# First weight set accumulated in PSUM under its LoRA product, x's second half in one load, half lots, one hold of GpSimd

**Profiler page.** One profiled execution on the slowest core, in us unless ns is written; L12 is line 12 of the kernel. 1 busy time (PEld: TensorE's weight loads), 2 busy tenths in 40 slices (PEclk: granted clock), 3 DMA queues, 4 the chain that ended last, 5 costly groups with the idle time before them and its releaser, 6 DMA issues.

```text
span 264.2 us, 3639 instructions
## 1 busy us (share of the span) xinstructions
PE 260.6 (99%) x1158; PEld 211.9 (80%) x1158; DVE 173.5 (66%) x287; ACT 175.3 (66%) x281; POOL 165.3 (63%) x198
## 2 busy tenths in 40 slices
PE   8999999999999999999999999999999999999995
PEld 2778888888888788888888888888888888888884
DVE  0783767385997936657594866657856567665665
ACT  2757464558725289888986887676777676775650
POOL 2256998966768978797539999456366366331100
PEclk9999999999999999999999999999999999999999
DMA  6997120201032112201202112202202205000004
GB/s 183 344 373 242 42 79 0 84 1 40 0 124 79 33 46 83 79 16 65 83 0 75 23 65 79 81 0 81 73 9 79 72 10 200 0 0 2 0 1 159
DMA packets 11379, 19.86 MB, mean 75 GB/s; under 512 B 2016, under 2 KB 2400, under 8 KB 11232
## 3 DMA queue, kind: packets, MB, share of 16 engines
q1 hardware_dynamic: 10784, 18.71, 21.6%
q10 hardware_dynamic: 576, 0.92, 1.1%
HBM read 17.53 MB, written 2.10 MB: 74 GB/s over the span
## 4 chain that ended last, share of the span: by engine, by line
PE 99%; DVE 0%; issue 0%
PE hid_ps L776 14%; PE hid_ps L780 14%; PE hid_ps L777 14%; PE out_ps L776 12%; PE out_ps L780 12%; PE out_ps L777 12%; PE out_ps L785 4%; PE out_ps L786 4%; PE out_ps L789 4%; PE hid_ps L1024 3%; PE hid_ps L822 2%; PE hid_ps L786 1%; PE hid_ps L785 1%; PE hid_ps L789 1%; PE hid_ps L973 1%; PE hid_ps L963 1%
## 5 line engine op out<-in xcount | busy, mean ns | idle before, releaser
L422 POOL TENSOR_TENSOR up_lo<-up_raw,up_hi 128x512 fp32r<-128x512 f32 x42 | 54.4, 1316 | 30.1 <-ACT up_hi L590 28.4
L622 ACT ACTIVATE hid_ps<-hid_ps,bias_sb 128x512 f32<-128x512 f32 x64 | 42.2, 659 | 29.1 <-DVE hid_ps L1151 18.0
L776 PE MATMUL hid_ps<-act_hi,up_hi 128*128 128x512 f32 x157 | 61.4, 391 | 0.0
L777 PE MATMUL hid_ps<-act_lo,up_hi 128*128 128x512 f32 x157 | 61.2, 390 | 0.0
L1125 DVE SCALAR_TENSOR_TENSOR hid_lo<-hid_ps,mix,hid_hi 128x512 fp32r<-128x512 f32 x64 | 47.9, 748 | 20.2 <-ACT hid_hi L636 19.7
L780 PE MATMUL hid_ps<-act_hi,up_lo 128*128 128x512 f32 x157 | 61.1, 389 | 0.0
L776 PE MATMUL out_ps<-hid_hi,down_hi 128*128 128x512 f32 x144 | 56.2, 390 | 0.0
L777 PE MATMUL out_ps<-hid_lo,down_hi 128*128 128x512 f32 x144 | 56.1, 389 | 0.0
L780 PE MATMUL out_ps<-hid_hi,down_lo 128*128 128x512 f32 x144 | 56.0, 389 | 0.0
L428 POOL TENSOR_TENSOR down_lo<-down_raw,down_hi 128x512 fp32r<-128x512 f32 x24 | 31.9, 1330 | 33.7 <-ACT down_hi L600 33.7
L636 ACT ACTIVATE hid_hi<-hid_ps,mix 128x512 fp32r<-128x512 f32 x64 | 44.1, 689 | 4.7
(11 more groups left out here) (110 smaller groups left out, 333.2 us busy)
## 6 DMA issues: line engine op xcount, KB each, us to landing
up_raw<-in_w SPq DMA_DIRECT2D x16, 256.0 KB, 2.8
down_raw<-in_w SPq DMA_DIRECT2D x16, 256.0 KB, 2.6
lora_raw<-in_lora SPq DMA_DIRECT2D x10, 256.0 KB, 5.6
down_raw<-in_woT SPq DMA_DIRECT2D x8, 256.0 KB, 3.6
up_raw<-in_wiT SPq DMA_DIRECT2D x7, 256.0 KB, 4.8
outT<-x_sb SPq DMA_DIRECT2D x6, 256.0 KB, 3.2
x_sb<-in_x1T SPq DMA_DIRECT2D x1, 1024.0 KB, 8.7
x_sb<-in_x0bT SPq DMA_DIRECT2D x2, 256.0 KB, 5.3
```

Source lines behind the costliest of these rows:

```text
L422: ins = eng.tensor_tensor(up_lo[:, n, cols], up_raw[:, n, cols], f32(up_hi[:, n, cols]), ALU.subtract)
L622: eng.activation(hid_ps[:, j, :], hid_ps[:, j, :], ACT.Gelu, bias=bias_sb[:, b, k, f:f + 1])\
L776: eng.matmul(out, w_h, a_h, start=start, stop=False, skip_group_check=onto)
L777: eng.matmul(out, w_h, a_l, start=False, stop=False, skip_group_check=onto)
```

**Timings so far.**

| what | value |
|---|---|
| median of 3 runs | 266.3 us (266.06 to 266.89) |
| the profiled execution | 266.01 us, span 264.2 us |
| TensorE matmul (PE) busy | 260.6 us, 99% |
| TensorE weight load (PEld) busy | 211.9 us, 80% |
| VectorE (DVE) busy | 173.5 us, 66% |
| ScalarE (ACT) busy | 175.3 us, 66% |
| GpSimd (POOL) busy | 165.3 us, 63% |
| chain that ended last | PE 99% |
| DMA share of 16 engines, 8 to 14 us and 14 to 20 us | 1.05 and 1.00 |
| DMA share, 26 to 60 us | 0.13 |
| the 13 fillers | 0.78 to 6.47 us |
| LoRA product of set 0 on PE | 6.40 to 7.11 us |
| the four fillers behind it | from 7.05, 1.05 us |

**Computes.**

```python
def cond(x, expert, wi, wo, ...):          # D = 256, F = 1024, rank 16 + 16, ALPHA = 2
    hidden = x @ wi.T
    hidden += ALPHA * (x @ common_wi_a.T) @ common_wi_b.T
    hidden += ALPHA * (x @ experts_wi_a[expert].T) @ experts_wi_b[expert].T
    hidden = relu(hidden)
    ...                                    # the same form with wo and its LoRA factors
x = x + ffn(cond(x, itok, ...))            # ffn: gelu experts, the top two by mean logits
```

**Patch.**

- Two of the fillers write the two PSUM banks that will hold the LoRA product of set 0 and signal `s_open`. ScalarE then copies the raw weights of set 0, divided by ALPHA, into these banks (`up0_under`), and the LoRA product is accumulated on top. `merge0` is gone: `up0_high` and `up0_low` read PSUM, times ALPHA.
- x's second half of tokens is loaded by one DMA of 512 KB in place of two of 256 KB, and one semaphore covers both.
- Lots 0 and 2 of sequence 0, of which only one half is used, are loaded in half.
- GpSimd waits for VectorE's low parts of lot 1 before its first `up_low`.
- Three fillers in place of four stand behind the LoRA product.
- Lot 3 is handled earlier on ScalarE and VectorE: ahead of the hidden tile 2.

```diff
...
@@ -248,6 +248,10 @@
 
             return {(0, 0): [0], (0, 2): [1]}.get((b, lot), [0, 1])
 
+        def made_of(b, lot):
+            made = parts(b, lot)
+            return slice(lot * LOT + made[0] * SW, lot * LOT + (made[-1] + 1) * SW)
+
 
         LORA_HI = [(0, 1), (0, 0), (0, 3), (0, 2)] + [lot for q in sorted(LORA_HI_AT) for lot in LORA_HI_AT[q]]
 
@@ -266,6 +270,10 @@
 
 
         FIRST_COLS = [slice(0, P), slice(P, SW), slice(SW, 2 * SW)]
+
+        def first_product(cols):
+            kd = cols.start // SW
+            return out_ps[:, kd, cols.start - kd * SW:cols.stop - kd * SW]
 
         def load_x0(eng, kd):
             eng.dma_start(x_sb[:, 0, 0, kd, :], x0T[kd, :, :]).then_inc(s_x0[kd], 16)
@@ -317,7 +325,7 @@
             def load_lora(b, lot, e):
                 if b:
                     eng.wait_ge(s_llo[0][lot], len(parts(0, lot)))
-                cols = block(lot, LOT)
+                cols = made_of(b, lot)
                 eng.dma_start(lora_raw[:, cols], lora[bass.ds(e, 1), :, cols].rearrange("e r c -> (e r) c"))\
                    .then_inc(s_lora[b][lot], 16)
 
@@ -336,8 +344,7 @@
             eng.dma_start(first_rows[:, :], early[bass.ds(e, 1), :, :].rearrange("e r c -> (e r) c"))\
                .then_inc(s_first_rows, 16)
             load_x0(eng, 1)
-            for kd in range(KD):
-                eng.dma_start(x_sb[:, 0, 1, kd, :], x0bT[kd, :, :]).then_inc(s_x0b[kd], 16)
+            eng.dma_start(x_sb[:, 0, 1, :, :], x0bT[:, :, :]).then_inc(s_x0b, 16)
             load_up(eng, 1)
             load_lora(0, 1, e)
             load_lora(0, 0, e)
@@ -478,6 +485,8 @@
 
             x0_low(eng, 0, 0)
             x0_low(eng, 1, 1)
+
+            eng.wait_ge(s_llo[0][1], 2)
             up_low(1)
             after((s_up_lo, 1))
             lora_low(0, 0)
@@ -562,22 +571,30 @@
                 eng.activation(act_hi[:, 0, kd * NT, :], x_sb[:, 0, 0, kd, :], ACT.Copy).then_inc(s_x0hi, 1)
 
             def x0b_high(kd):
-                eng.wait_ge(s_x0b[kd], 16)
+                eng.wait_ge(s_x0b, 16)
                 eng.activation(act_hi[:, 0, kd * NT + 1, :], x_sb[:, 0, 1, kd, :], ACT.Copy).then_inc(s_x0hi, 1)
 
             def lora_high(b, lot):
                 made = parts(b, lot)
                 to = slice(lot_at(b, lot) + made[0] * SW, lot_at(b, lot) + (made[-1] + 1) * SW)
-                raw = slice(lot * LOT + made[0] * SW, lot * LOT + (made[-1] + 1) * SW)
+                raw = made_of(b, lot)
                 eng.wait_ge(s_lora[b][lot], 16)
                 if b and lot >= 2:
                     eng.wait_ge(s_prod, product_count("d", lot - 1))
                 eng.activation(lora_st[:, to], lora_raw[0:LR, raw], ACT.Copy).then_inc(s_lhi, 1)
 
+            def up0_under():
+
+                eng.wait_ge(s_open, 1)
+                eng.wait_ge(s_up_raw[0], 16)
+                eng.activation(out_ps[:, 0:KD, 0:SW], up_raw[:, 0, 0:KD * SW].rearrange("p (k c) -> p k c", c=SW),
+                               ACT.Copy, scale=1.0 / ALPHA).then_inc(s_under, 1)
+
             def up0_high(n):
-                eng.wait_ge(s_merge0, n + 1)
+                if n == 0:
+                    eng.wait_ge(s_prod0, 1)
                 cols = FIRST_COLS[n]
-                eng.activation(up_hi[:, 0, cols], up_raw[:, 0, cols], ACT.Copy).then_inc(s_up0hi, 1)
+                eng.activation(up_hi[:, 0, cols], first_product(cols), ACT.Copy, scale=ALPHA).then_inc(s_up0hi, 1)
 
             def up_high(q):
                 n = q % NU
@@ -685,6 +702,7 @@
             load_x0(eng, 0)
             load_up(eng, 0)
             x0_high(0)
+            up0_under()
             up0_high(0)
             up0_high(1)
             x0_high(1)
@@ -696,10 +714,10 @@
             up_high(1)
             hid_high(0, 1)
             lora_high(0, 0)
+            lora_high(0, 3)
             hid_high(0, 2)
+            down_high(0)
             hid_high(0, 3)
-            down_high(0)
-            lora_high(0, 3)
             lora_high(0, 2)
             for q in range(1, NSET):
                 if seven(q):
@@ -904,7 +922,7 @@
             def out_free(q, j):
                 g, t = GROUP_FIRST.index(q), tiles(q)[j][1]
                 if g == 0:
-                    eng.wait_ge(s_merge0, len(FIRST_COLS))
+                    eng.wait_ge(s_up0lo, KD)
                     eng.wait_ge(s_merge, product_count("d", 0))
                 elif g <= NB:
                     eng.wait_ge(s_y, NT * KD * (g - 1) + KD * (t + 1))
@@ -945,11 +963,13 @@
             def first_up_factors():
 
 
+
                 eng.wait_ge(s_first_rows, 16)
+                eng.wait_ge(s_under, 1)
                 for n in range(4):
                     rows = block(n, G)
                     ins = eng.matmul(out_ps[:, n, 0:SW], first_rows[rows, 0:P], first_rows[rows, P:P + SW],
-                                     start=True, stop=True)
+                                     start=(n >= KD), stop=True, skip_group_check=(n < KD))
                     if n == 1:
                         ins.then_inc(s_prod0, 1)
                 ins.then_inc(s_prod, 1)
@@ -1023,9 +1043,13 @@
                 for _ in range(count):
                     eng.matmul(hid_ps[:, 0, :], filler[:, 0:P], filler, start=True, stop=True)
 
-            warm_up(WARM_UP)
+
+            for kd in range(KD):
+                ins = eng.matmul(out_ps[:, kd, :], filler[:, 0:P], filler, start=True, stop=True)
+            ins.then_inc(s_open, 1)
+            warm_up(WARM_UP - KD)
             first_up_factors()
-            warm_up(4)
+            warm_up(3)
             first_half()
             second_half()
             eng.wait_ge(s_merge, product_count("u", 1))
@@ -1082,21 +1106,11 @@
                 for n in parts(b, lot):
                     lora_lo(eng, b, lot, n)
 
-            def merge0(n):
-                if n == 0:
-                    eng.wait_ge(s_up_raw[0], 16)
-                    eng.wait_ge(s_prod0, 1)
-                cols = FIRST_COLS[n]
-                kd = cols.start // SW
-                eng.scalar_tensor_tensor(out=up_raw[:, 0, cols],
-                                         in0=out_ps[:, kd, cols.start - kd * SW:cols.stop - kd * SW], scalar=ALPHA,
-                                         in1=up_raw[:, 0, cols], op0=ALU.mult, op1=ALU.add).then_inc(s_merge0, 1)
-
             def up0_low(kd):
                 eng.wait_ge(s_up0hi, kd + 2)
                 cols = block(kd, SW)
-                eng.tensor_tensor(up_lo[:, 0, cols], up_raw[:, 0, cols], f32(up_hi[:, 0, cols]),
-                                  ALU.subtract).then_inc(s_up0lo, 1)
+                eng.scalar_tensor_tensor(out=up_lo[:, 0, cols], in0=first_product(cols), scalar=ALPHA,
+                                         in1=f32(up_hi[:, 0, cols]), op0=ALU.mult, op1=ALU.subtract).then_inc(s_up0lo, 1)
 
             def in_shape(w, product):
 
@@ -1230,9 +1244,6 @@
             eng.memset(y_sb[:, 0, 0:P], 0.0).then_inc(s_zero, 1)
             eng.wait_ge(s_zero, 1)
             eng.tensor_scalar(ones[:, :], y_sb[:, 0, 0:P], 0.0, 1.0, ALU.mult, ALU.add).then_inc(s_ones, 1)
-            merge0(0)
-            merge0(1)
-            merge0(2)
             up0_low(0)
             x0_low(eng, 1, 0)
             up0_low(1)
@@ -1242,9 +1253,9 @@
             lora_low(0, 1)
             hid_low(0, 1)
             merge_down(0, out_ps[:, 3, :])
+            lora_low(0, 3)
             hid_low(0, 2)
             hid_low(0, 3)
-            lora_low(0, 3)
             for q in range(1, N_COND):
                 if seven(q):
                     second_sum(q)
@@ -1387,7 +1398,7 @@
     arrays = {
         "ids": a["itok_B_0_7"].reshape(1, NB),
         "x0T": by_partition[0, :, 0].swapaxes(0, 1),
-        "x0bT": by_partition[0, :, 1].swapaxes(0, 1),
+        "x0bT": by_partition[0, :, 1],
         "x1T": by_partition[1],
         "wiT": up_sets(t(a["L0_cond_wi"])),
         "woT": down_sets(t(a["L0_cond_wo"])),
```

More of the change, by code:

```diff
@@ L182, in build @@
         s_x0 = [sem(f"s_x0{kd}") for kd in range(KD)]
-        s_x0b = [sem(f"s_x0b{kd}") for kd in range(KD)]
-        s_x1 = sem("s_x1")
+        s_x0b, s_x1 = sem("s_x0b"), sem("s_x1")
         s_first_rows = sem("s_first_rows")
@@ L203, in build @@
                              "s_last"))
-        s_up0lo, s_merge0, s_tok = sem("s_up0lo"), sem("s_merge0"), sem("s_tok")
+        s_up0lo, s_under, s_tok = sem("s_up0lo"), sem("s_under"), sem("s_tok")
+        s_open = sem("s_open")
         s_read = sem("s_read")
```

**Forecast.** The prediction took TensorE to bound the kernel, busy for 99% of the span. Its terms summed as 0.25 - 0.15 + 0.25 = 0.35 us, so 266.3 becomes 265.9 us, range 265.2 to 266.8 us.

**After the run.** The edit hardly moved the run time (-0.3%).

The changed kernel takes 265.42 us (median of 22 runs, 264.55 to 266.01), the kernel before 266.23 us in the same comparison (22 runs, 265.06 to 266.89). The ratio is 0.997, 95% interval 0.996 to 0.998: 0.8 us faster, about twice the 0.35 us that was forecast. The profiled execution took 265.44 us, with a span of 263.6 us against 264.2 us.

What follows compares the result with a forecast made beforehand.

Steps and rivals of the forecast that it cites:

- TensorE bounds the kernel: Whole kernel: TensorE is busy for 99% of the span; the change acts only in the first 20 us.
- Without the merge, the start was to gain 0.25 us: First real matmul, at 8.01: ScalarE reads PSUM directly, rounding comes 0.33 us earlier, fillers allow about 0.25 us.
- I charge 0.15 us for both: Loss from roundings awaiting x's whole second half, wanted near 10.6, and GpSimd's held subtraction ending near 14.5: 0.15 us.
- Lot 3, moved forward, was to gain 0.25 us: Near 18 us: VectorE's lot 3 subtractions before the hidden ones end TensorE's 0.49 us idle time, gaining 0.25 us.
- the outcome given 0.65: Whole kernel time: within 0.3% of the kernel before, chance 0.65.
- the one given 0.25: Whole kernel time: faster than the kernel before by over 0.3%, chance 0.25.

**Why the prediction missed half of the gain.**

The main cause of the measured gain is the hold of GpSimd: the changed kernel gains nothing that can be seen without it. With that single wait taken out it took 265.99 us, a ratio of 1.0001 (0.9985 to 1.0017) to the kernel before; with it, 265.42 us and 0.997. Within the changed kernel it is worth 0.57 us by the medians, where 0.81 us were measured in all. How it works is shown by the two traces. VectorE's two small subtractions for LoRA lot 1 (32 partitions by 256) take 0.86 us together when GpSimd is held, and 1.84 us when GpSimd's subtraction of the up weights starts 0.17 us after them. TensorE needs their result for the LoRA product of the first down set, and waits 0.76 us for it. Held, GpSimd is late for its own reader: TensorE's weight load waits 0.31 us there, and the matmuls lose 0.16 us.

The Trainium skill states the rule behind this, on the page "SBUF — State Buffer", section "Who interferes with whom": a VectorE instruction with two inputs in SBUF contends with a GpSimd instruction that reads SBUF, and the order of issue decides which of the two is blocked. The trace agrees: the second subtraction, started behind GpSimd's, took 1,396 ns in place of 418 ns and ended 0.3 us behind it. VectorE's `hid_lo` subtraction, whose one input lies in PSUM, kept its 0.69 us beside GpSimd's subtraction in the changed kernel:

```profile
12.96 0.69 DVE L1139 SCALAR_TENSOR_TENSOR hid_lo<-hid_ps,hid_hi 128x512 fp32r<-128x512 f32 x1
13.01 1.30 POOL L429 TENSOR_TENSOR up_lo<-up_raw,up_hi 128x512 fp32r<-128x512 f32 x1 [1.00 <-ACT lora_st L584]
```

Point by point:

- TensorE bounds the kernel, and what comes after the first 20 us moves as a block: right. In all eight profiles, of the kernel before, the changed kernel and six variants, the span is 245.9 to 246.1 us longer than the start of the LoRA product of up set 2, which came anywhere from 17.44 to 18.57 us.
- Without the merge, the start was to gain 0.25 us. The mechanism was right and the size too low at the place where it acts: from the LoRA product to the first real matmul it is 1.17 us, not 1.61 us. In the times it is not seen: with the merge put back into the changed kernel, the time was 265.51 us, though in that trace the way from the LoRA product of set 0 to that of up set 2 was 0.42 us longer (12.05 against 11.63 us). A likely reason, argued and not shown, is that x's second half lands at its own time, so that an execution whose fillers end early must wait for it; in these two traces that wait cost only 0.2 and 0.1 us. With the single load ScalarE could start on it at 9.0 to 9.7 us in four profiles; with two loads and no merge it started at 7.6 and 8.2 us in two.
- The step that failed is "I charge 0.15 us for both", the single load and the hold. Its direct costs were too low: the matmuls lost about 0.1 us at x's second half and 0.16 us at the held GpSimd's result. Above all the hold was set against the wrong alternative, as mere delay. The profile of before has GpSimd's subtraction at 12.75, when VectorE's second subtraction was already running, so VectorE lost nothing there, and GpSimd took 1.45 us in place of 1.30 us:

```profile
12.19 0.86 DVE L244 TENSOR_TENSOR lora_st<-lora_raw,lora_st 32x256 fp32r<-32x256 f32 x2
...
12.75 1.45 POOL L422 TENSOR_TENSOR up_lo<-up_raw,up_hi 128x512 fp32r<-128x512 f32 x1 [0.58 <-ACT up_hi L590]
```

In the changed kernel without the hold, GpSimd starts at 12.33, ahead of that second subtraction. One profile was taken for the rule, and a few tenths of a microsecond decide which engine blocks which. The sign was there: for lot 3 the same two subtractions took 2.03 us in the profile of before, not 0.86 us, having started beside a GpSimd subtraction that ran from 15.59 to 16.89. The prediction used that row only for the order of lot 3.
- Lot 3, moved forward, was to gain 0.25 us. In the trace it did (0.45 us in place of 0.71 us in front of its product), but with the old order put back the kernel took 265.22 us, not more. Here the term was too high; it has no effect that these times can show.
- The total, 265.42 us, was in the range, and 0.35 us was forecast where 0.81 us came. That it fell inside is partly luck: two terms that the times do not show, and one with the wrong sign that was the largest. The measured gain of 0.30% stands at the very border between the outcome given 0.65 and the one given 0.25.

What stays open is how the gain divides. The hold alone in the kernel before gave 265.62 us against 266.01 us (ratio 0.9982, 0.9964 to 1.0000). That would mean that the kernel before meets the same collision at lot 1 in some of its executions. Its one profile has none there, so this is argued and not shown. The merge left out alone, without the hold, gave 265.53 us against 266.22 us, and the same ratio 0.9982 (0.9962 to 1.0003), though its trace has the collision. Yet with the single load, the half lots and the new order beside it, and still no hold, nothing was gained (265.99 us). So the parts do not add up one by one; the half lots were not tried by themselves, and the cost of the single load is not settled. Where the fillers ended is known for the profiled executions alone, so their share in each median is not known either.

**What to carry to other kernels.**

When a change makes an engine earlier, read which instructions of VectorE and GpSimd will then lie side by side, and price a hold against the collision it prevents and not against the old trace. A profile in which two such instructions just miss each other says little of the next execution. And where the start of a kernel varies by more than the change is worth, read distances from a fixed instruction (here the first LoRA product) beside the times from the span's start. Such a distance is not proof either: with the merge put back it was 0.42 us longer, and the kernel no slower.

**What the runs showed of the hardware.**

The 13 fillers do not end at a fixed time. The LoRA product behind them started at 5.48, 5.71, 5.87, 5.96, 6.06, 6.07, 6.40 and 6.42 us in eight profiles, whatever the change. The weight loads of the kernel without the merge only, and then of the changed kernel without the hold, show two courses:

```profile
4.15 0.15 PEld L1045 LDWEIGHTS hid_ps<-const-bfloat16-1.0 128*128 128x128 bf16 x1 [0.28 <-issue]
4.52 0.54 PEld L1045 LDWEIGHTS hid_ps<-const-bfloat16-1.0 128*128 128x128 bf16 x3 [0.22 <-issue]
5.48 0.31 PEld L972 LDWEIGHTS out_ps<-first_rows 32*128 32x128 f32 x8 [0.43 <-DMA first_rows<-in_early]
```

```profile
5.00 0.15 PEld L1043 LDWEIGHTS hid_ps<-const-bfloat16-1.0 128*128 128x128 bf16 x1 [0.28 <-issue]
5.43 0.15 PEld L1043 LDWEIGHTS hid_ps<-const-bfloat16-1.0 128*128 128x128 bf16 x1 [0.28 <-issue]
6.42 0.33 PEld L970 LDWEIGHTS out_ps<-first_rows 32*128 32x128 f32 x8 [0.84 <-issue]
```

In the second the fillers of 512 columns stand 0.43 us apart to the last load, which is 1.2 columns per ns and fits the 1.2 GHz level. In the first, the last three loads are done in 0.54 us from 4.52, some 0.2 us apart (an estimate from that row), twice as fast, which fits 2.4 GHz. There, and in the kernel with two loads, the product then waited for its data and no longer for the fillers. The granted clock of the profile reads 1.00 over this stretch in every one of them, so here the pace is the better witness. The Trainium skill, "TensorE: Matmul & The Clock Gate", Part 1 on the clock gate, says that the number of slow matmuls at a kernel's start varies from run to run of one kernel. These starts, each of one execution of another kernel with the same 13 fillers, agree with it.

A VectorE subtraction on only 32 partitions is held up too: started behind GpSimd's on 128 partitions it ended 0.3 us after that one, 1,396 ns where the one before it took 418 ns.
